# Wider products, paired scores and a ring of twelve in a transformer block with routed experts

## The edit

- The state products use all 128 columns at once; the chunk states are kept for two head groups side by side (64 wide), and the masked states have zeros where heads differ.
- Scores are made for two steps of 128 tokens at once and moved by one instruction.
- Rows, results and destinations have twelve buffers in place of six.
- Of the layer norm's scaling, GpSimd keeps only the power; VectorE does the rest.
- For the last four tiles the token numbers come as a third extra column of each row, and are compared three tiles ahead.
- The tiles in the middle are written out, not looped. The plan of every engine and the PSUM banks of several results are new.

```diff
-ROW = D + 2
+ROW = D + 3
-RING = 6
+RING = 12
-        odd = sb("odd", [P, TB - 1, GW])
+        odd = sb("odd", [P, TB - 1, 2 * GW])
-        scores = sb("scores", [P, 2, G, M, C])
+        scores = sb("scores", [P, 2, G, 2, M, C])
+        AHEAD = 3
-        LOOPED = SENT // RING * RING
+        LOOPED = (SENT - AHEAD) // RING * RING
...
 # GpSimd
-                layernorm_scale(0, b, s_mv1, s_rs1)
+                pool.tensor_tensor(rstd[:, 0], veps[:, 0], power[:], ALU.pow).then_inc(s_rs1, 1)
...
             product(2)
             back_scale(1)
-            residual_bias(2)
+            sort(0, 0, 4)
             product(3)
-            sort(0, 0, 8)
+            sort(0, 4, 8)
             sort(1, 0, 2)
             back_scale(2)
             sort(1, 2, 8)
             residual_bias(3)
-            sort(2, 0, 2)
+            sort(2, 0, 1)
             back_scale(3)
-            sort(2, 2, 4)
+            sort(2, 1, 8)
             send(0, 0, 0)
-            sort(2, 4, 8)
-            send(1, 1, 0)
-            sort(3, 0, 2)
-            for j in range(2, 4):
+            sort(3, 0, 8)
+            for j in range(1, 18):
                 send(j, j % RING, j // RING)
-            sort(3, 2, 8)
-            for j in range(4, 18):
+            for j in range(18, PEELED):
                 send(j, j % RING, j // RING)
...
 # ScalarE
-                act.activation(scores[:, n % 2].rearrange("p g m i -> p g (m i)"), ps[:, 0:G, 0:M * C],
-                               ACT.Relu).then_inc(s_sc, 1)
+                act.activation(scores[:, n % 2].rearrange("p g t m i -> p g (t m i)"), ps[:, 0:G], ACT.Relu).then_inc(s_sc, 1)
...
 # TensorE, chunk_states
-                    for g in range(G):
-                        v = v_by_tile[0:n, t, g].unsqueeze(1).to_broadcast([n, last - first, M, HD])
-                        mm = pe.matmul(ps[GW * g:GW * g + GW, STATE_B[b], GW * first:GW * last].rearrange(
-                            "p (c m e) -> p c m e", c=last - first, m=M),
-                            k_tok[0:n, t, GW * g:GW * g + GW], v, start=(n == C and t == 0), stop=True,
+                    for r in range(0, G, 2):
+                        v = v_by_tile[0:n, t, M * r:M * r + 2 * M].unsqueeze(1).to_broadcast([n, last - first, 2 * M, HD])
+                        mm = pe.matmul(ps[GW * r:GW * r + 2 * GW, STATE_B[b], 2 * GW * first:2 * GW * last].rearrange(
+                            "p (c h e) -> p c h e", c=last - first, e=HD),
+                            k_tok[0:n, t, GW * r:GW * r + 2 * GW], v, start=(n == C and t == 0), stop=True,
                             skip_group_check=True)
 # TensorE, score: the mask for 2 * M * C columns, then for both steps t of the pair
+                for t in range(2):
+                    for half in range(2):
+                        at = P * (2 * pair + t) + C * half
+                        for g in range(G):
+                            mm = pe.matmul(ps[C * half:C * half + C, g, M * C * t:M * C * (t + 1)].rearrange(
+                                "p (m i) -> p m i", m=M), kT[GW * g:GW * g + GW, b % 2, at:at + C],
+                                q_exp[GW * g:GW * g + GW, b % 2, :, at:at + C], start=False, stop=True, skip_group_check=True)
 # TensorE, numerator
-                        for g in range(G):
-                            pe.matmul(ps[GW * g:GW * g + GW, NUM_B + half, C * t:C * t + C],
-                                      states[:, b % 2, slot(c), GW * g:GW * g + GW], qT[:, b % 2, C * c:C * c + C],
-                                      start=True, stop=False, skip_group_check=True)
+                        pe.matmul(ps[:, NUM_B + half, C * t:C * t + C], states[:, b % 2, slot(c)], qT[:, b % 2, C * c:C * c + C],
+                                  start=True, stop=False, skip_group_check=True)
...
 # VectorE, plan of the table's later parts and the first tiles
             back_statistics(3)
+            first_weights(2, 2)
+            first_weights(3, 3)
+            table(1, 0, 1)
+            first_weights(4, 4)
+            back_shift(3)
             table(1, 1, 7)
-            first_weights(3, 3)
-            first_weights(4, 4)
-            table(1, 7, 13)
             weigh(0, 0, 0)
-            table(1, 13, len(TABLE_STEPS[1]))
+            table(1, 7, len(TABLE_STEPS[1]))
+            weigh(1, 1, 0)
+            route(3, 0, 6)
             first_weights(5, 5)
-            weigh(1, 1, 0)
+            route(3, 6, 13)
             first_weights(6, 6)
             weigh(2, 2, 0)
-            route(3, 0, 13)
+            route(3, 13, ROUTE)
             weigh(3, 3, 0)
+            weigh(4, 4, 0)
             first_weights(7, 7)
+            table(2, 0, 3)
...
-            weigh(12, 0, 2)
+            weigh(12, 0, 1)
...
 # VectorE, tail
+                if SENT <= j + AHEAD < TILES:
+                    find_tokens(j + AHEAD, (j + AHEAD) % RING, (j + AHEAD) // RING)
                 weigh(j, j % RING, j // RING)
```

More of the change, by code:

```diff
@@ L39 @@
 CHUNKS = L // C
+PAIRS = TB // 2
 G, M = 4, 4
 GW = M * HD
-VW = HD + TB * G * GW
+VW = M * GW + GW
 FULL_AFTER = [-(-(TOPK * L * b - E * (P - 1)) // P) for b in (B - 2, B - 1)]
@@ L206, in block_kernel @@
         hid = [sb(f"hid{i}", [P, H]) for i in range(2)]
+        is_token = scores[:].rearrange("p n g t m i -> p (n g t m i)")[:, 0:DIRECT * L].rearrange("p (n l) -> p n l", l=L)
         yk = q_exp[:].rearrange("p b m (t d) -> p (b m) t d", d=D).rearrange("p (k r) t d -> p k (r t) d", k=TOPK)
@@ L239, in block_kernel @@
         s_fin, s_out = sem("s_fin"), sem("s_out")
-        s_tokens, s_zero, s_token, s_is_token, s_sum = (sem("s_tokens"), sem("s_zero"), sem("s_token"), sem("s_is_token"),
-                                                        sem("s_sum"))
-        LN_STEPS = 4
+        s_tokens, s_zero, s_is_token, s_sum = sem("s_tokens"), sem("s_zero"), sem("s_is_token"), sem("s_sum")
         ROUTE, RANKS_AT = 18, 256
         QKV_WEIGHTS, WEIGHTS = 2, 4
[L247 to L250, removed]
+        XT_B = (X_B, Y_B, Y_B, X_B)
+        KEY_B = (0, X_B, Y_B, Y_B)
+        QUERY_B = (1, Y_B, Y_B, X_B)
+        VALUE_B = (NUM_B, X_B, Y_B, X_B)
         K_TOK_B = (NUM_B + 1, X_B, X_B, X_B)
-        STATE_B = (X_B, X_B, X_B, X_B)
-        DEN_B = (Y_B, X_B, Y_B, Y_B)
+        STATE_B = (Y_B, X_B, X_B, Y_B)
+        DEN_B = (X_B, Y_B, Y_B, Y_B)
         OUT_B = (X_B, Y_B, Y_B, X_B)
[L255 to L258, removed]
+        X2T_B = (Y_B, Y_B, X_B, X_B)
+        LOGIT_B = (Y_B, Y_B, X_B, X_B)
+        RANK_B = (Y_B, X_B, Y_B, Y_B)
+        SET_V, SET_MASK, SET_BQ, SET_BV, SET_SPREAD, SET_ROWS, SET_ALL = 1, 3, 4, 5, 6, 8, 10
         LISTS = ["count", "up", "shift", "tiles_up", "tiles", "end", "at", "ahead", "begun", "behind", "clip", "start",
@@ L586, in _ @@
             front_k(0)
+            front_norm(1, 0, TB)
             keys_eps(0)
-            front_norm(1, 0, 2)
+            front_xT(1)
             keys_by_token(0)
[L590 to L594, removed]
+            front_norm(2, 0, TB)
             front_k(1)
             keys_eps(1)
-            score_out(0, 2)
-            front_norm(2, 2, 4)
-            score_out(0, 3)
+            score_out(0, 0)
+            score_out(0, 1)
             rden_out(0)
             keys_by_token(1)
+            front_xT(2)
             score_out(1, 0)
-            front_xT(2)
             front_k(2)
-            front_norm(3, 0, 2)
             keys_eps(2)
@@ L608, in _ @@
             rden_out(1)
[L609 removed]
+            front_norm(3, 0, 2)
+            keys_by_token(2)
             back_norm(0, 0, TB)
[L611 to L612 removed]
+            front_norm(3, 2, 4)
             back_x2T(0)
[L614 removed]
             back_logits(0)
@@ L618, in _ @@
             front_k(3)
+            back_exp(0)
+            back_norm(1, 0, TB)
             keys_eps(3)
             rden_out(2)
+            back_x2T(1)
             score_out(2, 1)
[L622 to L625, removed]
             back_logits(1)
-            score_out(2, 3)
+            keys_by_token(3)
             back_exp(1)
             score_out(3, 0)
-            keys_by_token(3)
+            back_norm(2, 0, TB)
+            rden_out(3)
+            back_x2T(2)
             score_out(3, 1)
[L632 to L635, removed]
             back_logits(2)
-            score_out(3, 3)
             back_exp(2)
@@ L652, in _ @@
             rows_out(5, 5)
-            hidden(4, 4)
             back_exp(3)
-            rows_out(6, 6)
-            for j in range(5, 18):
+            for j in range(4, 18):
+                hidden(j, j)
+                rows_out(j + 2, j + 2)
+            for j in range(18, PEELED):
                 hidden(j, j)
@@ L736, in score @@
                     r = g // 2
-                    pe.matmul(ps[:, g, 0:M * C].rearrange("p (m i) -> p m i", m=M),
-                              fold[C * r:C * r + C].rearrange("p a i -> p (a i)"),
```

(214 more changed lines are left out.)

128 lines of the change are left out of this document (48 added, 80 removed).

## The program it belongs to

```python
def attn(x, qkv_w, qkv_b, out_w, out_b):
    b, l, e = x.shape
    qkv = (x @ qkv_w.T + qkv_b).reshape(b, l, 3, 16, 8)
    q, k, v = jnp.transpose(qkv, (2, 0, 3, 1, 4))
    q, k = relu(q) + 1e-6, relu(k) + 1e-6
    kv = jnp.cumsum(jnp.einsum('bhld,bhle->bhlde', k, v), axis=2)
    k_cum = jnp.cumsum(k, axis=2)
    num = jnp.einsum('bhld,bhlde->bhle', q, kv)
    den = jnp.maximum(jnp.einsum('bhld,bhld->bhl', q, k_cum)[..., None], 1e-6)
    out = jnp.transpose(num / den, (0, 2, 1, 3)).reshape(b, l, e)
    return out @ out_w.T + out_b

def ffn(x, router_w, w1, w2):
    probs = softmax(x @ router_w.T)
    vals, idx = top_k(probs, 2)
    for eid in range(8):
        w = sum(where(idx == eid, vals, 0))
        out = out + w * (gelu(x @ w1[eid].T) @ w2[eid].T)
    return out

x = x + attn(layernorm(x))
x = x + ffn(layernorm(x))
```

## The kernel as it stood

| | before |
|---|---|
| median of 3 runs | 194.0 us (194.0 to 194.59) |
| the profiled execution | 192.35 us, span 190.4 us |
| TensorE matmul, busy | 164.2 us (86%) |
| VectorE, busy | 119.8 us (63%) |
| GpSimd, busy | 96.1 us (50%) |
| ScalarE, busy | 81.0 us (43%) |
| mean granted TensorE clock | 0.949 |

### Its profile

How to read it: one execution, slowest core, us unless ns; L and a number is a source line. 1 busy time by engine, 2 the same in 40 slices (tenths; PEclk the granted TensorE clock), 3 DMA queues, 4 the chain that set the end, 5 groups by cost and what they waited for, 6 DMA issues and landing times.

```text
span 190.4 us, 7800 instructions
## 1 busy us (share of the span) xinstructions
PE 164.2 (86%) x2811; PEld 134.2 (71%) x2812; DVE 119.8 (63%) x413; ACT 81.0 (43%) x158; POOL 96.1 (50%) x118
## 2 busy tenths in 40 slices
PE   7979899999999995795999995770799999999982
PEld 2346376577667763484999894770699999999972
DVE  6768783892999787587867874630034434444994
ACT  2075645648486244425866443030133434353310
POOL 5733542071077777756775787784034645454200
PEclk9999999999999999789999999696579999999997
DMA  5999600000000211113221322232112221214965
GB/s 159 259 348 437 219 3 3 3 3 7 5 3 17 62 47 31 59 32 93 65 86 45 85 84 71 71 120 76 48 43 76 69 83 56 72 52 141 232 186 152
DMA packets 19905, 17.63 MB, mean 93 GB/s; under 512 B 2589, under 2 KB 18335, under 8 KB 19616
## 3 DMA queue, kind: packets, MB, share of 16 engines
q1 hardware_dynamic: 17728, 13.00, 23.0%
q0 software_dynamic: 2144, 4.17, 6.2%
HBM read 10.89 MB, written 6.53 MB: 92 GB/s over the span
## 4 chain that ended last, share of the span: by engine, by line
PE 54%; issue 12%; POOL 10%; DVE 10%; DMA 5%; SPq 4%; ACT 2%; DVEq 1%; POOLq 0%; ACTq 0%
PE ps L872 15%; PE ps L857 14%; POOL sorted_rows L430 8%; PE ps L895 4%; PE ps L770 3%; PE ps L744 3%; PE ps L689 2%; PE ps L683 2%; PE ps L848 2%; DMA xs<-sorted_rows 2%; DVE x L1483 2%; SPq L299 2%; PE ps L714 1%; PE ps L737 1%; SPq L300 1%
## 5 line engine op out<-in xcount | busy, mean ns | idle before, releaser
L445 POOL DMA_INDIRECT results<-ys,dest x35 | 34.6, 990 | 31.0 <-DVE ys L1345 24.8
L872 PE MATMUL ps<-w,hid 128*128 x312 | 44.5, 288 | 4.8 <-DVE ys L1345 3.6
L872 PEld LDWEIGHTS ps<-w,hid 128*128 128x128 f32 x312 | 40.3, 202 | 6.4 <-issue 6.4
L857 PE MATMUL ps<-xsT,w1e 128*128 128x128 f32 x312 | 42.6, 282 | 0.0
L430 POOL DMA_INDIRECT sorted_rows<-rows,slots x32 | 32.2, 1006 | 15.4 <-issue 8.0
L857 PEld LDWEIGHTS ps<-xsT,w1e 128*128 128x128 f32 x312 | 39.4, 198 | 0.0
L577 ACT COPY xsT<-ps 128x128 f32<-128x128 f32 x39 | 10.4, 266 | 54.4 <-PE ps L848 54.4
L1322 DVE COPY w1e<-w 128x512 f32 x39 | 17.0, 436 | 18.1 <-issue 9.9
L1345 DVE TENSOR_SCALAR ys<-ps,xs 128x128 f32<-128x128 f32 x39 | 13.6, 348 | 23.1 <-PE ps L872 22.9
L583 ACT ACTIVATE hid<-ps 128x512 f32<-128x512 f32 x39 | 23.4, 601 | 3.2 <-PE ps L857 2.2
L539 ACT ACTIVATE scores<-ps 128x1024 f32<-128x1024 f32 x16 | 16.4, 1024 | 10.9 <-PE ps L744 10.9
(11 more groups left out here) (141 smaller groups left out, 236.1 us busy)
## 6 DMA issues: line engine op xcount, KB each, us to landing
xs<-sorted_rows SPq DMA_DIRECT2D x39, 65.0 KB, 1.9
w<-w1T SPq DMA_DIRECT2D x1, 2048.0 KB, 10.7
w<-w2T SPq DMA_DIRECT2D x1, 2048.0 KB, 15.1
q_exp<-results SPq DMA_DIRECT2D x8, 256.0 KB, 5.3
x_tok<-x SPq DMA_DIRECT2D x4, 256.0 KB, 3.4
out<-x SPq DMA_DIRECT2D x3, 256.0 KB, 3.6
results<-ys,dest POOLq DMA_INDIRECT x35, 2.2
sorted_rows<-padding SPq DMA_DIRECT2D x8, 65.0 KB, 1.8
```

What stands on the lines that cost most here:

```text
L445: pool.indirect_dma_start(out=results[:, :], out_offset=bass.IndirectOffsetOnAxis(ap=dest[t][:, 0:1], axis=0), in_=ys[t][:], in_offset=Non ...
L857: mm = pe.matmul(ps[:, HID_B + t % 2, P * c:P * c + P], w1e[t % W1S][:, P * c:P * c + P], xsT[t % 2][:], start=True, stop=True)
L872: mm = pe.matmul(ps[:, RES_BS[t % 2], 0:D], hid[t % 2][:, P * c:P * c + P], w2[:, bass.ds(w + D * c, D)], start=(c == 0), stop=(c == HC - 1))
```

## Measured

New time over old: 0.9363, so faster.

| | before | after |
|---|---|---|
| median | 194.3 us (194.0 to 195.21, 4 runs) | 181.26 us (179.75 to 182.47, 4 runs) |
| ratio | 1 | 0.9363, 95% interval 0.9306 to 0.942 |
| the profiled execution, its span | 192.35 us, 190.4 us | 181.85 us, 180.1 us |
| TensorE matmul, busy | 164.2 us (86%) | 163.4 us (91%) |
| VectorE, busy | 119.8 us | 122.1 us |

What follows compares the result with a forecast made beforehand. The prediction took TensorE to bound the first 88 us and the expert tiles, with a hole between. 194 less 10 (hole) less 4 (front) gave 180 us, range 174 to 187 us, faster by over 0.3% with chance 0.9.

Steps and rivals of the forecast that it cites:

- the ring: Six buffers for rows, results and destinations cause both TensorE waits; with twelve, the 10.6 idle us go, nearly all.
- The hole: TensorE at 113 to 135 us, busy 11.36 of 22 us; waits of 3.6 and 6.7 us go, counted as 10 us.
- the shorter wait: TensorE's 3.6 us in which a product waits for VectorE's result of an earlier tile; expected to go.
- the longer: TensorE's 6.7 us for rows of the last part, whose table, padding and first load stand behind VectorE; expected to go.
- The sorts ahead of the sends: On GpSimd, sorts of batch 3 go before the sends; named with twelve buffers and sooner padding for removing 10.6 idle us.
- The front: TensorE's work before the expert tiles, the first 88 us: 6 us saved in products and chunk states, 4 counted at the end.
- the four products by head group become one: three quarters of the 6.7 us go: State products on TensorE before the tiles: merging four into one was to save 5.0 us.
- perhaps 1 of 3.8 us: Chunk states on TensorE before the tiles: half the instructions but double the columns, so perhaps 1 us saved.
- The scores keep their columns: Score products on TensorE before the tiles: columns unchanged, no saving counted.
- The feared wait for the emptying of four banks: TensorE waits 2 us per pair of score steps while ScalarE empties banks: 16 us lost, 196 us; slower had chance 0.07.
- the tail: The time after the last tile: hardly changes, nothing counted.

## Afterwards

### Why the time fell as forecast, and where the forecast was wrong inside

The main cause is the ring: rows, results and destinations take turns in twelve buffers in place of six, so loads, and the padding transfers queued behind them, no longer wait for old tiles. With twelve buffers and little else the kernel before took 182.31 us in place of 192.73, ratio 0.9432 (0.9345 to 0.9519); the whole change gave 0.9363 (0.9306 to 0.942). The kernel after with six buffers took 196.91 us, ratio 1.0174 (1.007 to 1.0278). Side by side on one chip the whole change was 1.1 us shorter than the ring alone (181.76 against 182.9 us), with overlapping intervals.

- **The hole is worth 10 us: right in size, from two sources.** The forecast read two waits of TensorE between 113 and 135 us, 3.6 us for VectorE's result and 6.7 us for the rows of the last part of the tiles, and expected twelve buffers to remove both. From the first to the last tile the kernel after takes 10.6 us less than before, and the wait for rows is gone from TensorE's list. The forecast counted only idle time, and of that 8.2 us went: from 11.5 to 3.2 us in this stretch. The other 2.4 us are busy time of TensorE (81.33 to 78.97 us for as many matmuls, mean granted clock 0.93 and 0.97). Each of the two waits left a stretch at a granted clock of 0.54 and 0.50 behind it, 16 matmuls in 3.3 us and 20 in 5.0 us, where the kernel after starts 47 in 5.0 us at 1.00. The kernel after has a slow stretch of its own: it waits 3.3 us for VectorE's routing ahead of the tiles, and its clock is 0.88 over 88:113 where it was 1.00.
- **How the ring closes it: right for the shorter wait, by another path for the longer.** The forecast put both down to VectorE, held for sends; the table, the padding and the first load of the last part would stand behind it. The longer wait went without a change to the sorts or the table. Eight paddings, 8.15 us of issuing in a row, stood in SyncE's queue behind loads that the ring held. With six buffers and the paddings put between the loads one by one, the wait for rows fell from 6.7 to 0.7 us, and the kernel took 183.75 us, ratio 0.948 (0.9384 to 0.9576). The wait for VectorE's result stayed (3.1 us) there, and went with twelve buffers.
- **The sorts ahead of the sends: not shown to help.** The forecast named them beside the ring as a reason. The plan after has one send ahead of the last sort where the kernel before has four, and with six buffers the paddings start at 129.0 us and not at 122.0: 196.91 us in all. That kernel has the rest of the change too, so the share of this order is not isolated.
- **The front brings 4 us: wrong.** The step that failed is "the four products by head group become one: three quarters of the 6.7 us go". It counted instructions as if they ran one after the other. In the narrow form 224 instructions of 231 ns fill 6.7 us: 30 ns each, so nearly eight are under way at a time, and four groups cost 120 ns. The Trainium skill says this of the array, on the page "TensorEngine Tiling (Array Packing)", section "Key Properties": different tiles can load weights and multiply in parallel. The trace agrees, with a product of 231 ns every 30 ns. In the wide form 56 instructions of 279 ns fill 9.1 us: 163 ns each, 1.4 times the four narrow ones that each replaces. The arithmetic is the same: the four narrow products take the same masked states as the wide one, column block by column block over all 128 rows, and the zeros where heads differ stand in both kernels. The weight loads grew as well, from 4.2 us for 224 to 7.6 us for 56; whether they or the products set the 163 ns is not shown. The chunk states, doubled in width, went the same way: 3.8 to 6.0 us, where "perhaps 1 of 3.8 us" was to be saved. With both narrow forms put back alone the kernel took 183.09 us: TensorE was busy 3.2 us less up to the first tile, but stood 7.3 us for reasons that the trace does not name, so in the time neither form is shown to be ahead.
- **Where the paired scores saved, it was given back.** The forecast put this term at nothing ("The scores keep their columns"). Score products and their masks fell from 11.7 and 6.5 to 9.6 and 5.3 us, 3.3 us together, against 4.6 us that the wide forms added. What shortened them was not tested. The feared wait for the emptying of four banks did not come: TensorE waits 0.6 us for it.
- **The first tile did not start sooner, though its rows came sooner.** The first load leaves SyncE at 81.3 us in place of 84.7, so the sorts do end earlier. But in both kernels TensorE's order has the counts and ranks of batch 2 ahead of the first tile. After, TensorE is there 1.4 us sooner (82.2 against 83.6), but VectorE's routing ends 1.7 us later, so it waits 3.3 us in place of 0.2; what delayed the routing was not tested. The eight output products behind the counts then take 2.05 us in place of 1.13, at a granted clock of 0.50, and the first tile's product starts at 89.0 us in place of 87.9. Putting the first tile ahead of the counts was not tried.
- **The total.** Forecast: 10 for the hole and 4 for the front, 180 us; measured 181.26. In the traced pair the terms are 10.6 for the hole, -1.1 for the front and 0.8 for the tail, 10.3 together. The medians differ by 13.0 us, because the traced execution of the kernel before is 1.95 us under its median and that of the kernel after 0.59 us above. That the total was met closely is in part luck: the front's 4 us were not there.

### What to carry to other kernels

- Look along a queue that works in order for transfers that are ready early and stand behind ones that wait for a buffer. Here eight small paddings behind ring-held loads made the longest hole of the kernel, and moving them alone (183.75 us) did nearly what twice the buffers did (182.31 us).
- Before merging small matmuls into one wide one, divide the group's busy time by its count and compare with the mean of one: at 30 ns of busy time and 231 ns each they already run side by side, and the wide one took more of TensorE's busy time (163 ns against 120 for four). Look at the time as well: with the narrow ones put back the kernel was not faster (183.09 us against 181.26 and 181.76).
- When work for the next stage is ready sooner and that stage does not start sooner, look at what stands ahead of it in the engine's own order, and at which other engine that waits for. Here it was VectorE's routing, 1.7 us later than before.

### What the runs showed of the hardware that was not expected

- Each of the two idle spells of TensorE (3.6 and 6.7 us) was followed by matmuls at about half clock: granted 0.54 over 3.3 us and 0.50 over 5.0 us. In the kernel after, the 3.3 us wait before the first tile was followed in the same way, by 0.50 from 86 to 90 us. The Trainium skill's page "TensorE: Matmul & The Clock Gate", section "Part 1: The HAM clock gate", says that the clock is gated after idle time; the trace agrees, by these numbers.
- In the kernel with narrow products and paired scores, TensorE stood 7.3 us in all, up to 2.0 us at a time, 6.5 of them inside runs of value products. The kernel before has the same narrow forms and stands 1.0 us there; the kernel after stands 0.1 us. In the eight traces, all sixteen such stalls of 0.25 us or more between 10 and 92 us end 1.2 to 1.6 us after a 16 KB transfer landed on the queue `q8 instruction`. So long runs of short matmuls seem to outrun the supply of instructions; this is read from the times alone, and no run tested it.
